# Patches by chunk, an embedding by masked products, staged rows of image 1 and a second pair of score banks in an attention kernel

## The diff under test

It has four parts. Image 0's patches are copied chunk by chunk (six copies for `vh` and `vl` and two for `vr` a chunk), where chunks 1 to 5 went together; SP issues the ninth taps from chunk 3 on. The embedding is computed straight into its final layout by 16 products an image, each with a masked window of a wide weight tile, where four products and 16 DMAs did it. Image 1's eight groups of rows are computed early and kept in `mst`, in unused parts of `yf` and in `kf`, until they are split. From tile 19 on, scores alternate between `ps` and `pm` and are computed two tiles ahead. The side jobs are placed anew.

```diff
@@ -38,6 +38,12 @@
...
+DOUBLE = 19
+WIDE = 7 * C
+STAGES = 6
 KP = WL + 1
@@ -77,6 +83,7 @@
...
 IM2COL = len(SHIFTS) + 3
+NINTH = [(2 * CR, 0), (CR, 2 * CR)]
@@ -88,15 +95,15 @@
...
     ("conv1", 0, (7,)), ("match", 0, (6, 7)), ("inorm", 0, (0, 1)), ("mean", 1, (0,)), ("dup", 0, (0,)), ("keys", 0, (0, 1)),
-    ("after", 0, (0,)), ("ninth", 0, (0, 1)), ("weights", 1, (0,))]
+    ("after", 0, (0,)), ("ninth", 0, (0, 1, 2)), ("weights", 1, (0,)),
+    ("residual", 0, (0,)), ("residual", 1, (0,))]
...
     ("wst", 0, 1, 0, 1), ("bias_2", 1, 1, 0, 1), ("bias_1", 1, 1, 0, 1), ("conv2", 1, 2, 1, 1), ("bias_a", 0, 1, 2, 1),
-    ("emb", 0, 2, 4, 1), ("conv1", 1, 8, 7, 3), ("match", 1, 8, 7, 3), ("squares", 1, 1, 9, 1), ("dup", 1, 1, 29, 1),
-    ("after", 1, 1, 30, 1), ("norm", 1, 1, 20, 1), ("ek", 0, 2, 30, 1), ("residual", 0, 1, 36, 1), ("residual", 1, 1, 37, 1),
-    ("inorm", 1, 2, 42, 3), ("keys", 1, 2, 45, 3), ("wst", 1, 1, 57, 1), ("bias_a", 1, 1, 61, 1), ("emb", 1, 2, 65, 3),
-    ("ek", 1, 2, 85, 3),
+    ("conv1", 1, 8, 4, 3), ("squares", 1, 1, 6, 1), ("emb", 0, 2, 12, 6), ("norm", 1, 1, 17, 1), ("wst", 1, 1, 24, 1),
+    ("match", 1, 8, 24, 1.5), ("ek", 0, 2, 27, 1), ("bias_a", 1, 1, 28, 1), ("inorm", 1, 2, 30, 1), ("dup", 1, 1, 35, 1),
+    ("after", 1, 1, 36, 1), ("emb", 1, 2, 36, 3), ("keys", 1, 2, 42, 2), ("ek", 1, 2, 45, 1),
     ("stats", 0, 6, 98, 1), ("deviation", 0, 1, 105, 1), ("centre", 0, 1, 119, 1), ("x1n", 0, 3, 121, 3)]
@@ -105,9 +112,9 @@
...
 BEHIND_PE = {
-    "act": {"conv2": 1, "conv1": 1, "emb": 1, "ek": 1, "match": 4, "dup": 8, "after": 8},
+    "act": {"conv2": 1, "conv1": 1, "emb": 1, "ek": 1, "dup": 5, "after": 5},
     "dve": {"bias_2": 1, "bias_1": 1, "bias_a": 3, "conv2": 3, "conv1": 3, "emb": 3, "norm": 2, "inorm": 2, "keys": 2,
-            "match": 7, "dup": 7},
+            "match": 3, "dup": 3},
     "pool": {"norm": 3, "squares": 1, "deviation": 1}}
@@ -182,7 +189,7 @@
...
         wsf = sb("wsf", [C, 4 * C])
-        wa4 = sb("wa4", [128, 4, C])
+        wa4 = sb("wa4", [128, 4, WIDE])
         b1 = sb("b1", [96, 2])
@@ -233,7 +240,6 @@
...
             mimg = tmp("mimg", [96, BLOCKS * BLOCK], F32R)
-            emq = tmp("emq", [128, HL * KP])
             wimg = tmp("wimg", [96, L + 2 * (WL + 1)])
@@ -301,7 +307,6 @@
...
         s_after = sems("columns_after_copied")
-        s_emb = sems("embedding_in")
         s_sq = sems("squares")
@@ -348,6 +353,11 @@
...
+        def four_emptied(eng):
+            for n in range(nfour - 4, nfour):
+                wait_emptied(eng, *plan[n])
         def group(eng, name, b, i):
@@ -358,24 +368,18 @@
...
-        def ninth(eng, n, low, t, many=1):
-            src = F(mimg[64 + low:64 + low + CR, :])
-            at = src.offset + match_rows_at(1 + SHIFTS[2][0], t + 2, 0)
-            return eng.dma_start(F(vr[CR * n:CR * (n + 1), CHUNK * t:CHUNK * (t + many)]),
-                                 bass.AP(src.tensor, at, [[mimg.shape[1], CR], [BLOCK, many], [1, CHUNK]]))
+        def ninth(eng, rows, first, t):
+            at = match_rows_at(1 + SHIFTS[2][0], t + 2, 0)
+            return eng.dma_start(F(vr[first:first + rows, CHUNK * t:CHUNK * (t + 1)]), F(mimg[64:64 + rows, at:at + CHUNK]))
...
-            together = 16 * (3 if landed is s_vr else sum(n for _, n in SHIFTS))
-            if images == 1:
-                eng.wait_ge(landed[min(g, 1)], together if g else 48)
-            else:
-                eng.wait_ge(landed[g], (96, together + 48, 48)[min(g, 2)])
+            eng.wait_ge(landed[g], 16 * (len(NINTH) if landed is s_vr else len(SHIFTS)) * images)
...
-            for g in range(NCH if images > 1 else 2):
+            for g in range(NCH):
                 for landed in (s_vh, s_vl, s_vr):
@@ -400,7 +404,9 @@
...
-            return zt if t < FILL and t % 2 else ps
+            if t % 2 == 0 or FILL <= t < DOUBLE:
+                return ps
+            return zt if t < FILL else pm
@@ -456,6 +462,21 @@
...
                           .rearrange("k (p l) -> k p l", l=W)).then_inc(s_out, 16)
+        def stage(b, i):
+            slots = [mst[:, 0, :], mst[:, 1, :]]
+            if b:
+                wide = yf[0:96, :, :].rearrange("p k w -> p (k w)")
+                slots += [wide[:, L + HALF * n:L + HALF * (n + 1)] for n in range(4)]
+                wide = kf[b][0:96, :, :].rearrange("p k c -> p (k c)")
+                slots += [wide[:, HALF * n:HALF * (n + 1)] for n in range(2)]
+            return slots[i % len(slots)]
+        def staged_free(eng, i):
+            if i < 2:
+                eng.wait_ge(s_msp[0], ROWS - 1 + i)
@@ -500,7 +521,7 @@
...
-            def match_patches(b, t, many=1):
+            def match_patches(b, t):
@@ -508,35 +529,15 @@
...
                 pitch = mimg.shape[1]
-                cols = slice(CHUNK * t, CHUNK * (t + many))
                 for low, dst, done in ((0, vh, s_vh[t]), (CR, vl, s_vl[t])):
...
                         src = F(mimg[32 * k + low:32 * k + low + CR, :])
-                        at = src.offset + match_rows_at(1 + dx, t, 0)
-                        if many == 1:
-                            sp.dma_start(F(dst[3 * CR * k:3 * CR * k + n * CR, cols]),
-                                         bass.AP(src.tensor, at, [[pitch, CR], [BLOCK, n], [1, CHUNK]])).then_inc(done, 16)
-                        else:
-                            for row in range(n):
-                                to = F(dst[3 * CR * k + row:3 * CR * k + row + 1, cols])
-                                wide = dst.shape[1]
-                                to = bass.AP(to.tensor, to.offset, [[n * wide, CR], [1, CHUNK * many]])
-                                sp.dma_start(to, bass.AP(src.tensor, at + BLOCK * row,
-                                                         [[pitch, CR], [BLOCK, many], [1, CHUNK]])).then_inc(done, 16)
-                if b:
-                    for n, low in enumerate((0, CR, 0)):
-                        ninth(sp, n, low, t).then_inc(s_vr[t], 16)
-            def embedding(b):
-                wait_emptied(sp, "emb", b, 1)
-                if b:
-                    sp.wait_ge(s_mf, misc_no["ek", b - 1, 1] + 1)
-                for n in range(4):
-                    size = HL // 4 * KP
-                    for q in range(4):
-                        sp.dma_start(emb[C * n:C * (n + 1), size * q:size * (q + 1)],
-                                     emq[C * q:C * (q + 1), size * n:size * (n + 1)]).then_inc(s_emb[b], 16)
+                        src = bass.AP(src.tensor, src.offset + match_rows_at(1 + dx, t, 0), [[pitch, CR], [BLOCK, n], [1, CHUNK]])
+                        sp.dma_start(F(dst[3 * CR * k:3 * CR * k + n * CR, CHUNK * t:CHUNK * (t + 1)]), src).then_inc(done, 16)
+                if b or t >= NCH // 2:
+                    sp.wait_ge(s_zero, 3)
+                    for rows, first in NINTH:
+                        ninth(sp, rows, first, t).then_inc(s_vr[t], 16)
@@ -580,19 +581,19 @@
...
             ref_patches(0)
-            match_patches(0, 0)
-            match_patches(0, 1, NCH - 1)
+            for t in range(4):
+                match_patches(0, t)
             sp.wait_ge(s_tiles, NTILE_EDGES)
...
             row_after(0)
-            embedding(0)
+            match_patches(0, 4)
+            match_patches(0, 5)
             ref_patches(1)
...
             match_patches(1, 3)
-            embedding(1)
             match_patches(1, 4)
@@ -778,11 +779,10 @@
...
                         wait_emptied(pe, *plan[n - 4])
+                elif n < nfour + 2:
+                    four_emptied(pe)
                 elif n < ntail:
-                    wait_emptied(pe, *plan[max(n - 2, nfour - 1)])
-                elif n == ntail:
-                    wait_emptied(pe, *plan[ntail - 2])
-                    wait_emptied(pe, *plan[ntail - 1])
+                    wait_emptied(pe, *plan[n - 2])
                 elif n >= ntail + NTAIL:
@@ -839,14 +839,16 @@
...
                 v = x4[b][:, :].rearrange("p (i u j v) -> p i u j v", u=2, j=WL, v=2)
-                for k in range(2):
-                    last = nc.tensor.matmul(o[:, REFQ * k:REFQ * (k + 1)], wa4[:, :, :].rearrange("p q c -> p (q c)"),
-                                            v[:, :, i, :, k], start=True, stop=True)
+                for r in range(2):
+                    for n in range(4):
+                        at = C * (3 - n)
+                        last = nc.tensor.matmul(o[:, REFQ * r:REFQ * (r + 1)], wa4[:, 2 * i + r, at:at + 128],
+                                                v[:, :, n // 2, :, n % 2], start=n == 0, stop=n == 3)
                 last.then_inc(s_mf, 1)
...
-                pe.wait_ge(s_emb[b], 16 * 16)
+                wait_emptied(pe, "emb", b, 1)
                 pe.wait_ge(s_wd, 1)
@@ -878,8 +880,11 @@
...
                 b, i = g // NCH, g % NCH
-                if t > 1:
-                    pe.wait_ge(s_ex, t - 1 if t < FILL else t)
```

(43 more changed lines are left out.)

## What the kernel has to compute

```python
def _L0_conv_ref(x, W1, b1, a1, W2, b2, a2, Wa, ba, aa, Wd, bd):
    s, k = 2, 3                                   # kernel = 6
    embed_w = prelu(conv1x1(x, Wa, ba), aa)       # values: 32 channels, 48x48
    match_in = prelu(conv1x1(x, W1, b1), a1)      # queries: 16 channels, 48x48
    raw_w = extract_patches(embed_w, kernel, s)
    ref = x.reshape(B, C, H // s, s, W // s, s).mean(axis=(3, 5))
    ref = prelu(conv1x1(ref, W2, b2), a2)         # keys: 16 channels, 24x24
    w = extract_patches(ref, k, 1)
    wn = (w / norm).reshape(B, -1, C // 2 * k * k)
    xp = extract_patches(match_in, k, 1).reshape(B, -1, C // 2 * k * k)
    yi = jnp.einsum('blc,bqc->blq', wn, xp)       # 576 keys x 2304 queries
    yi = jax.nn.softmax(yi * SOFTMAX_SCALE, axis=1).reshape(B, L, H, W)
    yt = jax.vmap(tconv)(yi, raw_w)               # transposed conv, stride 2
    yd = conv(yt, Wd, stride 2, pad 1) + bd
    return yd / 6.0

x = x + _L0_conv_ref(_gn(x), ...)                 # x: 2 x 32 x 48 x 48, f32
x = x + dct2(_gn(x))
```

## Baseline

| What | Value |
|---|---|
| median of 3 runs | 233.08 us |
| lowest and highest | 232.84 and 234.24 us |
| profiled execution's own time | 233.31 us |
| its span in the profile | 231.5 us |
| TensorE matmul busy | 184.0 us (79%) |
| VectorE busy | 143.1 us (62%) |
| ScalarE busy | 118.7 us (51%) |
| GpSimd busy | 118.5 us (51%) |
| chain of waits that ended last | PE 50%, DVE 21%, ACT 8%, SP's queue 8%, issue 6%, DMA 4% |

### Profiler output for the unedited kernel

The page is one execution under the profiler, slowest core; times in us unless marked ns, Lnnn a source line. Parts: engine busy times, 40 slices in busy tenths (PEclk is TensorE's granted clock), DMA queues, the critical chain, the costliest instruction groups (busy, mean ns, idle before and its releaser), DMA issues.

```text
span 231.5 us, 3433 instructions
## 1 busy us (share of the span) xinstructions
PE 184.0 (79%) x1094; PEld 146.5 (63%) x1094; DVE 143.1 (62%) x291; ACT 118.7 (51%) x217; POOL 118.5 (51%) x105
## 2 busy tenths in 40 slices
PE   0396549209697984996999979999978999799993
PEld 0342539209374973884888858877856876578790
DVE  5669875303588688278265676566679379678301
ACT  4876614304999835474456646655555336224300
POOL 8352220000787997848929398998578950000000
PEclk9999556656999797699799999999999999999555
DMA  5290179882113000444533201144035100002413
GB/s 151 52 224 13 21 121 155 110 155 73 33 36 62 4 0 6 81 78 82 151 101 91 43 0 30 34 81 73 3 79 125 50 3 0 1 0 54 76 28 52
DMA packets 16552, 14.68 MB, mean 63 GB/s; under 512 B 9590, under 2 KB 14262, under 8 KB 16342
## 3 DMA queue, kind: packets, MB, share of 16 engines
q1 hardware_dynamic: 15046, 13.42, 29.8%
q10 hardware_dynamic: 1488, 1.04, 1.6%
HBM read 2.14 MB, written 1.18 MB: 14 GB/s over the span
## 4 chain that ended last, share of the span: by engine, by line
PE 50%; DVE 21%; ACT 8%; SPq 8%; issue 6%; DMA 4%; ACTq 1%; DVEq 0%
PE yt L934 13%; PE zt L918 10%; PE ps L892 10%; SPq L524 7%; DVE negm L1416 3%; ACT nt L1124 3%; DVE v L1477 3%; PE zt L954 3%; PE ps L918 3%; DMA vl<-mimg 2%; DVE mst L1317 2%; DVE yf L1433 2%; DVE mimg L1352 2%; DMA par<-params 2%; SPq L517 2%
## 5 line engine op out<-in xcount | busy, mean ns | idle before, releaser
L709 POOL TENSOR_TENSOR nt<-nt 128x599 f32<-128x599 f32 (+1 forms) x51 | 69.7, 1366 | 42.5 <-ACT nt L1132 38.2
L934 PE MATMUL yt<-yf,kf 125*128 125x384 f32 (+1 forms) x120 | 50.8, 508 | 2.7 <-DVE yf L1433 2.7
L918 PEld LDWEIGHTS zt<-ident,nt 128*125 128x125 f32 (+1 forms) x300 | 40.3, 182 | 11.9 <-issue 3.1
L1124 ACT ACTIVATE nt<-ps,negm 128x576 f32<-128x576 f32 x31 | 23.0, 741 | 41.6 <-DVE negm L1416 41.6
L918 PE MATMUL zt<-ident,nt 128*125 128x128 f32 (+1 forms) x300 | 42.7, 280 | 0.0
L1416 DVE TENSOR_REDUCE negm<-ps 128x1 f32<-128x576 f32 x31 | 23.4, 755 | 18.7 <-PE ps L892 18.5
L1132 ACT ACTIVATE nt<-nt,rps 128x599 f32<-128x599 f32 x36 | 28.6, 795 | 7.1 <-DVE rps L1423 7.0
L892 PE MATMUL ps<-wh,vh 128*128 128x288 f32 x62 | 18.6, 384 | 12.1 <-ACT nt L1124 8.4
L892 PEld LDWEIGHTS ps<-wh,vh 128*128 128x128 f32 x62 | 10.7, 211 | 19.2 <-ACT nt L1124 15.7
L934 PEld LDWEIGHTS yt<-yf,kf 125*128 125x128 f32 (+1 forms) x120 | 19.2, 197 | 3.9 <-DVE yf L1433 3.3
L1433 DVE COPY yf<-zt 125x384 f32<-125x384 f32 (+1 forms) x28 | 19.4, 693 | 3.5 <-issue 2.6
(11 more groups left out here) (171 smaller groups left out, 322.1 us busy)
## 6 DMA issues: line engine op xcount, KB each, us to landing
nt<-nt SPq DMA_DIRECT2D x12, 285.2 KB, 3.3
vh<-mimg SPq DMA_DIRECT2D x14, 72.0 KB, 2.6
vl<-mimg SPq DMA_DIRECT2D x14, 72.0 KB, 2.5
vh<-mimg SPq DMA_DIRECT2D x8, 120.0 KB, 5.2
vl<-mimg SPq DMA_DIRECT2D x8, 120.0 KB, 4.9
emb<-emq SPq DMA_DIRECT2D x32, 18.8 KB, 1.8
v<-x SPq DMA_DIRECT2D x2, 288.0 KB, 3.9
v<-vr SPq DMA_DIRECT2D x2, 288.0 KB, 5.1
```

The lines of the kernel that those rows point to most:

```text
L709: pool.tensor_tensor(nt[:, dst, (to + 1) * KP + 1:(to + 1) * KP + 1 + n], nt[:, one, (row1 + 1) * KP + 1:(row1 + 1) * KP + 1 + n], nt[:, o ...
L918: last = nc.tensor.matmul(turned(sums_bank(m), n, column), keys_at(tile, r + dr, n, shift), ident[:, :], start=at == 0, stop=at == len(wor ...
L934: nc.tensor.matmul(yt[:, k % 2, 0:CHUNK], kf[b][0:n, blk, :], yf[0:n, blk, :], start=blk == 0, stop=blk == KB - 1).then_inc(s_mb, 1)
L1124: nc.scalar.activation(strided(nt[:, tile_of(g, jb), :], KP + 1, (KP * HL // 2, 2), (KP, HL // 2), (1, WL)), strided(scores_of(t)[:, 0, :] ...
```

## Forecast, written ahead of the run

Ahead of tile 11 the pipeline fill bounds it, with ScalarE the limit from 64 to 76 us; behind the fill, TensorE. Sum: 233.1 - 8.2 - 2 + 3.2 - 3 + 1 = 224.1 us; predicted 224 us, range 217 to 231 us.

## Timing with the edit

New time over old: 0.9546, so faster.

The changed kernel took 223.31 us (median of 4 runs, 220.61 to 223.58) against 233.04 us before. The ratio is 0.9546, with a 95% interval of 0.9466 to 0.9627: 9.7 us faster. The profiled execution took 223.39 us, with a span of 221.6 us. TensorE's busy share rose from 79% to 84% of the span.

The account below looks back on a forecast made before the run.

Parts of the forecast that it names:

- the term for the added products: Embedding, 16 products an image for 4: 3.2 us each image; image 0's mostly in slack, image 1's TensorE-bound: +3.2 us.
- the one for the second pair of banks: From tile 19 on: removes TensorE's waits for the exponential, 8.4 us in eight waits; counted as -3 us.
- the hole before tile 3: Fill, 43 to 52 us: tile 3's 8.2 us wait for the bulk copy vanishes and reaches the end, -8.2 us.
- The kept rows: 64 to 76 us, ScalarE the limit: eight 0.54 us copies move towards TensorE's part; half of 4.3 us counted, -2 us.
- a way to become slower: Tiles 11 to 18: split burst and added products stall steps, clock falls, about 236 us; slower by over 1%: 0.05.
- The burst on VectorE, +1 us: Image 1's splits in a denser burst delay some maxima on VectorE; estimated at +1 us.

## Looking back

### Why the prediction was right in total and wrong in three of its terms

The forecast was 224 us (its terms add up to 224.1 us), and 223.3 us was measured. That the total holds so closely is luck, as errors cancel: the term for the added products was 1 to 2 us too small, the one for the second pair of banks about 2 us too favourable, and a gain of 3 to 4 us was not in the sum at all.

**The main cause, rightly named: the copy by chunks closes the hole before tile 3.** The prediction counted -8.2 us, the whole wait of tile 3 for one bulk copy of five chunks. With the bulk copies alone put back into the changed kernel the wait was there again at 8.8 us, and the kernel took 231.0 us for 223.3 us: 7.7 us, most of the 9.7 us. The method was right too. The queue of SP in the kernel before spent 17.5 us on issuing the bulk copies (start, us):

```profile
30.49 8.94 SPq L524 DMA_DIRECT2D vh<-mimg  x8
39.48 8.57 SPq L524 DMA_DIRECT2D vl<-mimg  x8
```

In the changed kernel chunk 1 was issued from 31.53 to 35.55 us, and tile 3 started at 39.91 us without a wait. Behind the fill TensorE has too little slack to absorb the lead: with the bulk copies back the last group of products with values ("the last values" below) starts 8.1 us later.

**What the step left out: VectorE stands at the same copies.** Chunked copies alone in the kernel before took 230.1 us for 233.0 us, under half of the hole. VectorE reached the first split of image 1, which may overwrite the image only when image 0's last patches have landed, and stood there for 6.0 us, with the maxima queued behind it. Yet such a wait does not undo the gain by itself: in the changed kernel with only image 1's rows at their old places VectorE waited 7.6 us, and the kernel took 225.5 us, 5.5 us less than with the bulk copies back.

**The kept rows: right size, wrong reason.** The prediction gave image 1's rows, kept in free buffers until they are split, -2 us for relieving ScalarE, which was busy 11.70 of 12 us. With image 1's rows back at their old places the changed kernel took 225.5 us, 2.2 us more (3.4 us by the start of the last values). But the trace shows VectorE waiting 7.6 us for patches at its first split: the kept rows take a blocked instruction out of the way of the maxima queued behind it. ScalarE is relieved as well (10.15 us busy from 64 to 76 us), and no run separates the two.

**The masked products: +3.2 us was too little.** With a quarter of the products (4 an image for 16) the kernel took 218.0 us: they cost 5.3 us (4.5 us by the start of the last values). The prediction put image 0's in slack, at nothing, and image 1's where TensorE is the limit, at 3.2 us. It was the other way round: image 0's cost 3.3 us by tile 12 and image 1's about 1.1 us more by tile 18. The slack was probably the hole, which the same change closes; without it TensorE is busy 19.57 of 23.34 us from tile 4 to tile 10. In the profiled execution the first half of image 0's ran at the low clock (3.21 us for 8 products, where the second half of image 1's took 2.21 us). Image 1's were also moved ahead of tile 18; their first half stands between tiles 10 and 14, where TensorE is busy only 15.88 of 20.68 us.

**The second pair of score banks: -3 us was far too much.** With one pair alone the kernel took 221.5, 221.5, 225.5 and 226.3 us, where the changed kernel took 220.6 to 223.6 us; the totals settle nothing at this size. From tile 18 to the last values, at the same clock of 1.00, it took 93.51 us for 92.69 us: 0.8 us. The 8.4 us of waits for the exponential were summed over the whole span; from 103 us on only 3.6 us of them stood before, and in the changed kernel 2.5 + 1.4 us still do. TensorE is busy 85.4 of 92.7 us there, so a tile that is computed earlier mostly swaps places with other work.

The Trainium skill, "TensorE: Matmul & The Clock Gate", section "HAM oscillation — how this bites in real kernels", reports for another kernel that double-buffering PSUM gave no further gain once TensorE was kept busy; the 0.8 us here agree.

**The unforeseen gain: the granted clock.** If single parts put back may be added up, 7.7 + 2.2 - 5.3 + 0.8 = 5.4 us of the 9.7 us are explained by the runs, and 4.3 us are left; by the starts of the last values 8.1 + 3.4 - 4.5 + 0.8 = 7.8 us of 10.9 us, and 3.1 us are left. The traces show a low clock where they can lie. The kernel before, windows from tile 14 to tile 18 and from there to the last values (length, busy us of PE, PEld, DVE, ACT, POOL, then the clock):

```profile
88.33:108.37 20.04, 17.42 (x95) 14.10 (x95) 12.60 (x25) 11.44 (x23) 14.46 (x11) 0.83 0.40 69
108.37:205.96 97.59, 89.83 (x561) 73.44 (x562) 65.76 (x119) 49.23 (x86) 63.12 (x48) 0.98 0.23 52
```

The changed kernel, tile 14 to tile 18:

```profile
85.49:102.33 16.84, 15.92 (x111) 13.82 (x110) 13.31 (x24) 11.12 (x24) 10.02 (x9) 1.00 0.35 60
```

More matmuls (111 for 95) take 3.2 us less. With TensorE busy throughout, the low level would have cost (1 - 0.83) x 20.04 = 3.4 us, and behind tile 18 (1 - 0.98) x 97.59 = 2.0 us, together 5.4 us. As TensorE was busy only 17.42 of the 20.04 us, this is an upper bound; the 3 to 4 us that are left fit under it. Another cause stands in the same stretch: in the kernel before TensorE waited for image 1's keys, 1.15 us just before tile 18 and 0.95 us behind its first product, and the changed kernel has no such wait.

The gain is one behind tile 14. (Between tiles 10 and 14 both kernels lose up to 1.7 us in this way, by clocks of 0.90 and 0.92.) From tile 4 to tile 10 the changed kernel is the one that loses, up to 3.5 us at 0.85 where the kernel before lost 0.5 us at 0.97; that loss is already inside the 7.7 us of the copies. The prediction named the clock from tile 11 to 18 only as a way to become slower. How the clock falls is seen in TensorE's timeline of the kernel before:

```profile
88.33 0.54 PE L892 MATMUL ps<-wh,vh 128*128 128x288 f32 x2 [1.78 <-ACT nt L1124]
...
91.13 1.65 PE L934 MATMUL yt<-yf,kf 125*128 125x384 f32 x2 [1.47 <-DVE yf L1433]
92.57 1.49 PE L918 MATMUL zt<-ident,nt 128*100 128x128 f32 x6
```

After two gaps of 1.78 and 1.47 us the same product with values takes 1.65 us, where it took 0.81 us at 85.08 us. That this gain lies at this clock is argued from the traces, and no run shows it by itself; which part of the change keeps the clock up stays open. With chunked copies alone in the kernel before it was still 0.82 from tile 14 to 18. It was 1.00 in every variant of the changed kernel: with the bulk copies back, with one pair of banks, with a quarter of the products, with the old places of image 1's rows, with its embedding late, and with keys and residual late. So none of these parts is needed by itself, the added products included. The embedding by DMAs was not put back, nor several of these parts together.

**The burst on VectorE, +1 us,** was not measured by itself. In the changed kernel TensorE waits 3.3 us for tile 12's exponential before tile 13, and tiles 12 to 14 take 13.0 us. They took 9.8 us with image 1's rows at their old places, and also 9.8 us with the splits left in their burst and image 1's embedding moved behind tile 18 (with one pair of banks). So up to 3.3 us are lost where the burst meets the embedding, and how much of it is the burst's stays open.

### What to carry to other kernels

When a load is split so that its first consumer starts earlier, look at what may start only when its last piece has landed: if that stands in an engine's queue ahead of critical work, a part of the wait moves there, and it has to be moved too for the full gain. Slack that is read from a trace in the very hole that a change closes need not be slack after it. Waits summed over a span are no measure of what double buffering gives; count those of the stretch where it acts, and expect less where the engine is full.

### What the runs showed of the hardware

The granted clock has two levels here, and matmuls change length with it: a pair of 128x288 score products takes 0.42 to 0.43 us or 0.68 us from start to end, and the products with values 0.81 or 1.49 to 1.65 us. By the Trainium skill, "TensorE: Matmul & The Clock Gate", section "What's actually happening", these are 2.4 and 1.2 GHz, and idleness lowers the level; the gaps shown above agree. The moment at which the level falls, and how long it stays low, differ from execution to execution. Tile 5 in the changed kernel, then with one pair of banks, which differs only behind tile 18:

```profile
46.56 0.54 PE L897 MATMUL zt<-wh,vh 128*128 128x288 f32 x2 [2.77 <-ACT nt L1133]
```

```profile
45.73 0.79 PE L900 MATMUL zt<-wh,vh 128*128 128x288 f32 x2 [2.75 <-ACT nt L1136]
```

After nearly the same wait the first starts at the high level and falls two products later; it is low for the longer time, and tiles 5 to 8 take 12.05 us at a mean clock of 0.72. The second starts low and is high again by tile 6; the same tiles take 10.18 us at 0.83. One execution of the changed kernel took 220.6 us at a mean clock of 0.903, the other three 223.2 to 223.6 us at 0.892. A variant that wins under 3 us has to be compared by stretches at the same clock.

A split of a row group on VectorE takes about 0.44 us, or up to 1.68 us. Lines of the changed kernel's timeline around tile 12, then one of the kernel before where GpSimd is idle:

```profile
69.91 5.99 POOL L710 TENSOR_TENSOR nt<-nt 128x624 f32<-128x624 f32 x4
...
71.45 1.68 DVE L1363 TENSOR_TENSOR mimg<-yf,mhi 96x288 fp32r<-96x288 f32 x1
...
77.31 3.63 POOL L710 TENSOR_TENSOR nt<-nt 128x624 f32<-128x624 f32 x2
77.36 0.44 DVE L1363 TENSOR_TENSOR mimg<-yf,mhi 96x288 fp32r<-96x288 f32 x1
```

```profile
25.08 0.45 DVE L1352 TENSOR_TENSOR mimg<-mst,mhi 96x288 fp32r<-96x288 f32 x1 [0.24 <-ACT mhi L1048]
```

The Trainium skill, "VectorE: DVE Perf Modes", section "Two Vector instructions with no wait between them", says that the second read interface to SBUF, which an instruction with two SBUF inputs uses, is shared with GpSimd; the 1.68 us beside running GpSimd sums agree with that. But a sum running beside a split is not enough to make it slow: the split at 77.36 us lay wholly beside a sum and took 0.44 us. No run here separates the two engines.
